# W_v centred before the K moments, held-back constants, spread weight loads and last row sums through TensorE in a transformer layer on 8 cores

**Trace summary.** One profiled execution on the slowest core, in us unless ns is written; L12 is line 12 of the kernel. 1 busy time (PEld: TensorE's weight loads), 2 busy tenths in 40 slices (PEclk: granted clock), 3 DMA queues, 4 the chain that ended last, 5 costly groups with the idle time before them and its releaser, 6 DMA issues.

```text
span 2421.1 us, 31984 instructions; the slowest of 8 cores (2405.3 to 2421.1 us)
## 1 busy us (share of the span) xinstructions
PE 2322.5 (96%) x11284; PEld 1019.3 (42%) x11284; DVE 835.9 (35%) x1503; ACT 595.0 (25%) x756; POOL 78.3 (3%) x148
## 2 busy tenths in 40 slices
PE   5899999999878799999999999999999999999999
PEld 2344444444333244444444444444444444444444
DVE  3442246666552145333333332111233333333011
ACT  2344347777663232011111110000111111110000
POOL 1000000000000000000000000000000000000000
PEclk9999999999988899999999999999999999999999
DMA  9524111212554740324432245677124432244872
GB/s 158 102 35 70 18 27 37 55 38 46 106 89 86 178 139 14 68 49 83 83 63 51 52 78 109 166 163 172 36 48 83 83 63 51 52 79 75 193 155 88
DMA packets 59592, 202.33 MB, mean 84 GB/s; under 512 B 10512, under 2 KB 14992, under 8 KB 51248
## 3 DMA queue, kind: packets, MB, share of 16 engines
q0 software_dynamic: 23808, 139.99, 33.2%
q1 hardware_dynamic: 35632, 60.29, 8.0%
HBM read 314.75 MB, written 25.49 MB: 141 GB/s over the span
## 4 chain that ended last, share of the span: by engine, by line
PE 86%; DMA 7%; DVE 4%; issue 2%; ACT 1%; DVEq 0%; SPq 0%; ACTq 0%; POOL 0%; POOLq 0%
PE pq L341 86%; DMA wc_rl<-linv_d 2%; DMA dw_ev<-xo_oc 1%; DMA wc_lt<-lrow_d 1%; DMA lrow_d<-wc_l 1%; DMA linv_d<-wc_lr 1%; DMA pp_xlnown<-x_tiles 0%; DMA wkv_wk<-wk_h 0%; DVE pp_acat L993 0%; DVE wkv_wv L824 0%; DVE wc_acc L968 0%; DVE wc_acc L972 0%; DVE wc_qv L940 0%; ACT wc_p L1228 0%; DVE pq L846 0%
## 5 line engine op out<-in xcount | busy, mean ns | idle before, releaser
L341 PE MATMUL pq<-dv_xln,dw_wsl 128*128 128x512 bf16 x3584 | 810.1, 379 | 0.1
L341 PEld LDWEIGHTS pq<-dv_xln,dw_wsl 128*128 128x128 bf16 x3584 | 350.2, 98 | 424.3 <-issue 3.5
L1228 ACT ACTIVATE ds_s<-pq 128x512 bf16<-128x512 f32 x224 | 122.2, 595 | 1131.8 <-PE pq L341 1131.8
L341 PE MATMUL pq<-dx_x2s,dw_wsl 128*128 128x512 bf16 x1792 | 390.4, 379 | 1.7 <-DVE ds_x L1163 1.4
L1228 ACT ACTIVATE wc_p<-pq,gl_nb 128x1024 bf16<-128x1024 f32 (+4 forms) x288 | 296.4, 1042 | 121.8 <-PE pq L341 119.2
L1163 DVE TENSOR_TENSOR ds_x<-ds_s,pq 128x512 bf16<-128x512 bf16 x108 | 74.3, 688 | 650.3 <-PE pq L341 643.4
L341 PEld LDWEIGHTS pq<-dx_x2s,dw_wsl 128*128 128x128 bf16 x1792 | 174.8, 98 | 214.4 <-issue 4.5
L341 PE MATMUL pq<-wc_p,pp_V 128*128 128x512 bf16 (+3 forms) x576 | 165.4, 370 | 21.9 <-DVE wc_acc L970 13.4
L1194 DVE TENSOR_TENSOR dx_stg<-pq,dx_stg 128x512 f32<-128x512 f32 x64 | 41.7, 687 | 331.4 <-PE pq L341 301.9
L341 PE MATMUL pq<-dp_c,dw_wsl 128*128 128x512 bf16 x512 | 149.5, 379 | 1.7 <-DVE dp_d L1121 1.7
L341 PE MATMUL pq<-pp_xlnown,wc_wq 128*128 128x512 bf16 x512 | 147.5, 384 | 2.2 <-DVE wc_q L915 2.2
(11 more groups left out here) (160 smaller groups left out, 1548.2 us busy)
## 6 DMA issues: line engine op xcount, KB each, us to landing
dw_wsl<-w_h POOLq DMA_DIRECT2D x56, 1216.0 KB, 9.4
dw_wsl<-w2b_h POOLq DMA_DIRECT2D x16, 960.0 KB, 10.5
dw_wsl<-w2a_h POOLq DMA_DIRECT2D x16, 896.0 KB, 9.8
wa_xr<-x_tiles POOLq DMA_DIRECT2D x6, 2048.0 KB, 15.7
wc_wq<-wq_h POOLq DMA_DIRECT2D x16, 512.0 KB, 5.9
wc_rl<-linv_d SPq DMA_DIRECT2D x16, 512.0 KB, 5.0
dw_ev<-xo_oc SPq DMA_DIRECT2D x32, 256.0 KB, 4.1
wo_w<-wo_h POOLq DMA_DIRECT2D x16, 512.0 KB, 13.2
```

Source lines behind the costliest of these rows:

```text
L341: return e.matmul(out, w, x, start=start, stop=stop, skip_group_check=True)
L1228: return e.activation(out=out, in_=src, func=func, **kw)
```

**Timings so far.**

| what | value |
|---|---|
| time, median of 3 runs | 2418.31 us |
| time of the profiled execution | 2422.6 us |
| its span on the slowest core (core 1) | 2421.1 us |
| spans of the eight cores | 2405.3 to 2421.1 us |
| busy over the span: TensorE, VectorE, ScalarE | 96%, 35%, 25% |

**Task.**

```python
x = x + attn(layernorm(x))   # x: (2, 4096, 2048)
x = x + ffn(layernorm(x))
# attn
q = x @ wq + bq; k = x @ wk + bk; v = x @ wv + bv     # 16 heads of 128; k, v: 4 heads
scores = einsum("bqhgd,bkhd->bhgqk", q, k) / sqrt(128) # causal
out = softmax(scores) @ v  ->  out @ wo + bo
# ffn: 8 experts, 2 of them per token (rank 32); W1, W3: 7168 x 2048, W2: 2048 x 7168
x2 = silu(x @ W1.T + lora1_e) * (x @ W3.T + lora3_e)
out = sum_k rw_k * (x2_k @ W2.T + lora2_e(x2_k))
```

**Patch.** In the front, the sums of W_v are put before and after the matmuls of the first moments, the centring of W_v comes ahead of the first chunk's K output on VectorE, the first V product starts on the first centred quarter of W_v, and ScalarE squares the second chunk before it writes the first chunk's K. Four constants are loaded at the start; the V bias waits for the first x tile, and eleven others, the gate's weights among them, wait for the third x tile; the gate's column sums move behind the K and V stage.

In the later part, W_o tiles 0 to 5 are loaded one by one during heads 4 to 12 in place of all at once before head 12, tiles 8 to 15 at intervals of four score pairs in heads 14 and 15, the first four FFN slabs after every third output product, and the next four residual tiles before the FFN slabs. The last head's row sums go from the copied sums through two TensorE products with selector constants, then Ln and Exp(-x) on ScalarE, into the tile that normalises. The diff is cut to this core; constants, arenas and names of semaphores are left out.

```diff
...
@@ -260,11 +267,11 @@
             if j == 0:
                 return p
             if j == 1:
-                return 5 + p
+                return 4 + p
             return 5 * j - 1 if p == 0 else 5 * j + p
 
         def n_ksq(j):
-            return 4 if j == 0 else 39 if j == LASTK else 5 * j + 5
+            return 8 if j == 0 else 39 if j == LASTK else 5 * j + 5
 
         def ln_rows(j):
             return rs_t[j % 2]
@@ -302,7 +309,7 @@
             return ((g - 1) * NPR + JN + 1 + g - 1) % 2 if g else 1
 
         def o_bank(m):
-            return (pb[7], pb[0], pb[1], pb[2])[m] if m < 4 else pb[7 if m % 2 == 0 else 4]
+            return (pb[7], pb[0], pb[1])[m] if m < 3 else pb[7 if m % 2 == 0 else 4]
 
         ln2_at = {17: (1,), 19: (2,), 21: (3,), 23: (4,), 24: (5,), 26: (6,), 27: (7,), 28: (8,), 29: (9,)}
         nmr, rsb = rbb[:, 0:TD], rbb[:, TD:2 * TD]
@@ -391,10 +398,11 @@
             def v_mm(j, sub):
                 n = j * 4 + sub
                 e.wait_ge(*x_sem(j, 3))
-                e.wait_ge(S['wv_ctr'], 4)
                 if n >= 2:
                     e.wait_ge(S['v_out'], n - 1)
                 for hc in range(NCH):
+                    if n == 0 and hc % 4 == 0:
+                        e.wait_ge(S['wv_ctr'], hc // 4 + 1)
                     i = mm(c_v[sub % 2][:, 0:512], x_view(j)[:, hc, sub * 128:(sub + 1) * 128],
                            wv_sb[:, hc * 512:(hc + 1) * 512], hc == 0, hc == NCH - 1)
                 i.then_inc(S['v_pe'], 1)
@@ -405,31 +413,33 @@
                 for hc in range(4 * p, 4 * p + 4):
                     i = mm(c_v[0][:, 0:512], onb_sb, wk_sb[:, hc * 512:(hc + 1) * 512], hc == 0, hc == NCH - 1)
             i.then_inc(S['wk_sum'], 1)
-            e.wait_ge(S['dC1'], d_c1)
-            for hc in range(NCH):
-                i = mm(pb[5][0:32, 0:1], wgt_sb[:, hc * 32:(hc + 1) * 32], ocf_sb, hc == 0, hc == NCH - 1)
-            i.then_inc(S['nsw_pe'], 1)
+
+            def wv_sum(p):
+                e.wait_ge(S[f'dV{p}'], 16)
+                for hc in range(4 * p, 4 * p + 4):
+                    i = mm(c_v[1][:, 0:512], onb_sb, wv_sb[:, hc * 512:(hc + 1) * 512], hc == 0, hc == NCH - 1)
+                if p == 3:
+                    i.then_inc(S['wv_sum'], 1)
+
             for p in range(4):
                 for kv in range(NKV):
                     k_mm(0, kv, 4 * p, 4 * p + 4)
                 sums(0, p)
+            wv_sum(0)
+            wv_sum(1)
             moments(0)
-            e.wait_ge(S['nsw'], 1)
-            for p in range(4):
-                e.wait_ge(S[f'dV{p}'], 16)
-                for hc in range(4 * p, 4 * p + 4):
-                    i = mm(c_v[1][:, 0:512], onb_sb, wv_sb[:, hc * 512:(hc + 1) * 512], hc == 0, hc == NCH - 1)
-            i.then_inc(S['wv_sum'], 1)
+            wv_sum(2)
+            wv_sum(3)
             for j in range(NCK):
                 if j:
                     for kv in range(NKV):
                         k_mm(j, kv)
-                        if kv == 0:
+                        if j == 1 and kv == 0:
+                            k_norm(0)
+                        if kv == (1 if j == 1 else 0):
                             moments(j)
                 for sub in range(4):
                     v_mm(j, sub)
-                    if j == 0 and sub == 0:
-                        k_norm(0)
                     if j < LASTK:
                         sums(j + 1, sub)
                     if j and sub == 1:
...
@@ -470,7 +482,7 @@
             def scores(h, j):
                 kv, n, r = h // 4, h * NPR + j, s_slot(h, j)
                 if n == 0:
-                    e.wait_ge(S['k_out'], 4 * NCK)
+                    e.wait_ge(S['nsw'], 1)
                 elif n == 1:
                     e.wait_ge(S['qn'], 1)
                 elif j == JN + 1 and h + 1 < NH:
@@ -537,12 +549,12 @@
                     e.wait_ge(S['norm'], NH - 1)
                     if m == 0:
                         e.wait_ge(S['q_out'], 4 * NH)
-                    elif m < 4:
+                    elif m < 3:
                         e.wait_ge(S['exp'], NH * NPR)
+                    elif m == 3:
+                        e.wait_ge(S['acc'], 5 * NH)
                     elif m == 4:
                         e.wait_ge(S['xres'], 1)
-                    elif m == 5:
-                        e.wait_ge(S['acc'], 5 * NH)
                     else:
                         e.wait_ge(S['xres'], m - 1)
                 if hi == NH:
@@ -556,7 +568,12 @@
             q_mm(0, 0, 0, NCH)
             e.wait_ge(S['kmax'], 2)
             e.wait_ge(S['rs'], 3 * NCK)
+            e.wait_ge(S['dC1'], d_c1)
             mm(st_b[:, 0:NKV], onf_sb, kmc[:, 1:5], True, True).then_inc(S['kmax_pe'], 1)
+            e.wait_ge(S['k_out'], 4 * NCK)
+            for hc in range(NCH):
+                i = mm(pb[0][0:32, 0:1], wgt_sb[:, hc * 32:(hc + 1) * 32], ocf_sb, hc == 0, hc == NCH - 1)
+            i.then_inc(S['nsw_pe'], 1)
             q_mm(0, 1, 0, NCH)
             q_mm(1, 0, 0, NCH)
             q_norm(0)
@@ -580,6 +597,11 @@
             outputs(NH - 1, NPR - 2)
             outputs(NH - 1, NPR - 1)
             o_mm(0, 6, NH - 1)
+            e.wait_ge(S['exp'], NH * NPR)
+            e.wait_ge(S['l_sb'], NH)
+            e.wait_ge(S['dS'], 32)
+            mm(pb[2][:, 0:512], sela_sb, l_sb, True, True)
+            mm(pb[3][:, 0:512], selb_sb, l_sb, True, True).then_inc(S['lb_pe'], 1)
             for m in range(1, 4):
                 o_mm(m, 0, NH - 1)
 
...
@@ -854,6 +881,8 @@
                 n = 4 * j + sub
                 e.wait_ge(S['v_pe'], n + 1)
                 e.wait_ge(S['rtok'], 2 * j + 2)
+                if n == 0:
+                    e.wait_ge(S['dBv'], 16)
                 e.scalar_tensor_tensor(V_sb[:, n * 512:(n + 1) * 512], c_v[sub % 2][:, 0:512],
                                        rtok[j % 2][:, sub:sub + 1], bvr_sb, op0=ALU.mult, op1=ALU.add).then_inc(S['v_out'], 1)
 
@@ -882,14 +911,9 @@
 
             centre(wk_sb, c_v[0], 'wk_sum', 'wk_ctr')
             e.memset(nsw, 0.0).then_inc(S['nsw_z'], 1)
-            e.wait_ge(S['nsw_pe'], 1)
-            e.wait_ge(S['nsw_z'], 1)
-            e.tensor_scalar_mul(nsw[0:32, 0:1], pb[5][0:32, 0:1], -1.0).then_inc(S['nsw'], 1)
             moments(0)
-            for kv in range(NKV):
-                k_out(0, kv)
+            centre(wv_sb, c_v[1], 'wv_sum', 'wv_ctr')
             std_column(0)
-            centre(wv_sb, c_v[1], 'wv_sum', 'wv_ctr')
             for j in range(NCK):
                 if j:
                     for kv in range(NKV):
@@ -903,7 +927,10 @@
                     std_column(j)
                 for sub in range(4):
                     v_out(j, sub)
-                    if sub == (1 if j else 0):
+                    if j == 0 and sub < 2:
+                        k_out(0, 2 * sub)
+                        k_out(0, 2 * sub + 1)
+                    if sub == (1 if j else 3):
                         k_norm(j)
 
             def q_evac(g, half):
...
@@ -995,20 +1025,24 @@
                 i.then_inc(S['norm'], 1)
 
             e.wait_ge(S['k_max'], NCK)
+            e.wait_ge(S['dC1'], d_c1)
             e.reduce_max(kmc[:, 0:1], kmx, axis=AXX).then_inc(S['kmax'], 1)
             e.wait_ge(S['kmax'], 1)
             e.tensor_scalar_mul(kmc[:, 1:5], sel4_sb, kmc[:, 0:1]).then_inc(S['kmax'], 1)
             e.wait_ge(S['kmax_pe'], 1)
             e.tensor_copy(kmax, st_b[:, 0:NKV]).then_inc(S['kmax'], 1)
+            e.wait_ge(S['nsw_pe'], 1)
+            e.wait_ge(S['nsw_z'], 1)
+            e.tensor_scalar_mul(nsw[0:32, 0:1], pb[0][0:32, 0:1], -1.0).then_inc(S['nsw'], 1)
             q_evac(0, 0)
             q_evac(0, 1)
             e.wait_ge(S['kmax'], 3)
+            q_evac(1, 0)
             q_norm(0)
             q_bound(0)
+            q_evac(1, 1)
             for v in range(3):
                 q_select(0, v)
-            q_evac(1, 0)
-            q_evac(1, 1)
             for h in range(NH):
                 g = h + 2
                 for j in range(NPR):
@@ -1043,7 +1077,6 @@
             o_evac(NH - 1, 'B')
             l_copy(NH - 1)
             o_evac(NH - 1, 2)
-            l_recip(NH - 1)
             normalise(NH - 1)
 
             def apply(tt, q):
@@ -1262,6 +1295,8 @@
             for p in range(4):
                 squares(0, p)
             moments(0)
+            for p in range(4):
+                squares(1, p)
             for kv in range(NKV):
                 k_out(0, kv)
             for j in range(NCK):
@@ -1274,9 +1309,7 @@
                         if kv >= 1:
                             k_out(j, kv - 1)
                     k_out(j, NKV - 1)
-                else:
-                    squares(1, 0)
-                if j < LASTK:
+                if 0 < j < LASTK:
                     for sub in range(3):
                         squares(j + 1, sub + 1)
 
@@ -1300,6 +1333,12 @@
```

(79 more changed lines are left out.)

**Outcome.** The kernel now needs 1.3% less time.

The changed kernel takes 2387.13 us (median of 4 runs, 2386.65 to 2388.22) against 2417.84 us before (2416.75 to 2419.1): ratio 0.9873, 95% interval 0.9861 to 0.9885, a gain of 31 us. Forecast were 2361 us, in a range of 2345 to 2384, so the direction was right and the gain, 57 us, almost twice too large. In the profiled execution the slowest core is now core 3, with a span of 2385.6 us, where it was core 1 with 2421.1 us.

What follows compares the result with a forecast made beforehand. The prediction took TensorE (96% busy) to bound the kernel, so only its idle time and slow clock could be won: 2418 - 12 (front) - 45 (later part) = 2361 us, range 2345 to 2384.

Steps and rivals of the forecast that it cites:

- 45 from the later part: Attention and output projection: of 60 us in TensorE waits and slow clock, 45 expected back, as some transfers still compete.
- one load at a time should leave about a fifth: Attention's later heads: accumulator-copy waits of 13.4 and 6.1 us, during W_o load bursts, should fall to about a fifth.
- The front, 12 us: Before and during the first V products: earlier W_v centring, shorter queues and a steadier clock should gain 12 us.
- the 9 us that were forecast: Front: of TensorE's 13.33 us idle until W_v is centred, about 9 us should go.
- the 3 us taken for shorter queues and the clock: Front: shorter queues ahead of W_k and x and a clock that stays up add perhaps 3 us.
- The last head's row sums, 5.3 us hidden: End of attention: products with selectors make the last head's 5.3 us HBM trip short enough to hide.
- The residual tiles, 20.8 us: Output projection: waits of 13.6 and 7.2 us stand behind one 35.78 us residual tile, now loaded before the FFN slabs.
- The clock, about 14 us: Later part: clock of 0.53 to 0.90 around the waits costs about 14 us more, counted in the 60 us.
- The strongest way to the other side: Heads 4 to 15: spread W_o loads cost TensorE some 3 us each, projection still starves; about 2440 us; slower 0.03.

**Why the prediction was wrong in size and right in direction.**

Forecast were 2361 us, 57 us of gain: 12 from the front and 45 from the later part. The changed kernel takes 2387.1 us, a gain of 31.

The main cause of the gain is that large transfers and small urgent ones collide less. Undoing single parts shows it: with the FFN slabs again issued together and ahead of the residual tiles the kernel took 2397.5 to 2400.3 us and the output projection 13.3 us more on the median core; with W_o loaded in two bursts again it took 2391.9 to 2393.0 us and attention 8.0 us more; with the old front 2396.4 to 2399.5 us, and the first score came 4.8 us later.

The main cause of the miss is the loads of the last eight W_o tiles, which the change puts into heads 14 and 15 (of 0 to 15): with six of them left out the kernel took 2369.9 and 2371.7 us. The second cause is a front that gives back most of its lead.

- **The W_o loads, "one load at a time should leave about a fifth" of 19.5 us: failed.** TensorE's waits for the accumulator copies, 19.5 us on core 1 before, were to fall to about 4 us; 11.0 us are left on core 3 and 7.8 to 11.0 on the eight cores. For tiles 0 to 5, loaded one at a time and 25 us or more apart (the last of them in head 13), the step held: the trip of head 11, which their burst had held up, is back to 11.0 us in the table below. Tiles 8 to 15 overwrite the input of the Q products and are loaded after the last of these. The timeline of GpSimd on core 3 after the change shows the first six of them four to five microseconds apart:

```profile
...
674.20 0.53 POOL L1457 DMA_DIRECT2D wo_w<-wo_h  x1 [24.77 <-PE pq L348]
678.58 0.53 POOL L1457 DMA_DIRECT2D wo_w<-wo_h  x1 [3.85 <-PE pq L348]
...
692.80 0.53 POOL L1457 DMA_DIRECT2D wo_w<-wo_h  x1 [4.45 <-PE pq L348]
697.69 0.53 POOL L1457 DMA_DIRECT2D wo_w<-wo_h  x1 [4.37 <-PE pq L348]
712.18 0.53 POOL L1457 DMA_DIRECT2D wo_w<-wo_h  x1 [13.96 <-PE pq L348]
716.95 0.53 POOL L1457 DMA_DIRECT2D wo_w<-wo_h  x1 [4.24 <-PE pq L348]
...
```

  In that stretch (680 to 700 us, core 1) the transfer engines are busy for 0.68 of the time, at 131 GB/s. Each head's row sums make four hops through HBM in the same time. The trip of head 13 took 27.2 us on core 1 before the change (first and last hop: start, length, what; from 695.59 to 717.75 + 5.05):

```profile
...
695.59 6.36 DMA lrow_d<-wc_l
...
717.75 5.05 DMA wc_rl<-linv_d
...
```

  After the change it took 21.0 us on core 3, and 13.1 us on core 4 with six of the eight loads left out. The table has the time from the issue of a trip's first hop to the issue of its last, lowest and highest of the eight cores, us:

| | head 11 | head 13 | head 14 |
|---|---|---|---|
| before | 17.5 to 19.8 | 20.5 to 22.2 | 5.9 to 7.2 |
| the change with W_o in two bursts again | 17.5 to 19.0 | 21.5 to 23.0 | 6.1 to 7.3 |
| after | 11.0 | 12.2 to 13.2 | 11.6 to 13.1 |
| after, six W_o loads left out | 11.0 | 9.3 | 5.9 to 7.3 |

  So spacing the last eight loads shortened the trip of head 13 and doubled that of head 14, which the burst had left alone. With the six loads left out the waits for accumulator copies fell to 0.5 to 2.1 us, the wait of 2.5 us (core 3) before the first W_o product, for the normalisation of head 14, was gone, and attention fell from 406.7 to 393.3 us on the median core. The loads need not stand there: the first product that reads one of these eight tiles, the ninth, starts after 761.77 us on core 3, 88 us after the first of them was issued. No run loaded them later, where they would meet the slabs and residual tiles. The Trainium skill, "DMA: Bandwidth & Descriptors", section "Queues, rings and completion order", says that each transfer engine takes turns between its queues and drains a whole packet of one before it switches; that fits a last hop of head 13 of 5.6 to 8.0 us beside the loads and 3.4 to 4.0 us without, though no run here looked at single packets.

- **The front, 12 us: mis-sized, 3.6 us at the first score.** The first V product did start 11.9 us sooner on the median core (64.9 to 53.0), as forecast. Then the lead went in three steps. That product goes at the pace of the centring, 2.2 us for a quarter: TensorE's waits for the centring fell from 13.3 us (core 1) to between 5.7 and 6.9 us, and not by the 9 us that were forecast. In the second chunk the moments were moved behind a second K product; the VectorE chain behind them (LayerNorm of the own tiles between the K outputs) lets ScalarE square the third x tile only late, and TensorE waits 5.5 us for that, where it waited 2.1; the sixteen matmuls behind the wait take 5.56 instead of 3.63 us. At the first V product of the third chunk 4.9 us of the lead are left. And the stretch from the last V product to the first score, in which the gate's sums now stand, grew from 14.2 to 15.4 us on every core. With the moments back behind the first K product the wait was 2.1 us and the first score came another 5.0 us sooner. The prediction followed the lead to the first V product and not to the next place where another engine's chain ends last. Of the 3 us taken for shorter queues and the clock, the first K product shows 1.8 (26.2 to 24.4 us).

- **The last head's row sums, 5.3 us hidden: right as far as the trace shows.** No wait for the last normalisation is left on the slowest core; the 2.5 us that carry the same name stand before the first W_o product and belong to head 14. This part was not undone by itself.

- **The residual tiles, 20.8 us: right in kind.** On core 3, 6.3 + 1.3 us are left, on core 0 1.3. The prediction put all 20.8 us behind the one tile that took 35.78 us to land; by the timeline before the change that tile, landed at 807.12 us, ended only the wait of 6.5 us. The one of 10.6 us had ended at 796.35 us behind another residual tile, and 3.0 us at 771.37 us, before either. What is left differs from core to core: the projection takes 146.0 us on one and 155.9 on another. With the slabs spaced twice as wide the waits for residual tiles were 1.3 us on every core, so slabs, residual loads and stores do still collide, as the prediction held.

- **The clock, about 14 us: about half came back.** By the prediction's own sum (busy time times the missing share of the granted clock), 6.9 us are left on core 3 from 620 to 840 us and 6.2 on core 1, most of it from 700 to 740 us, behind the waits that are left. With the six W_o loads left out the granted clock from 676 to 730 us is 1.00 on all cores.

- **The strongest way to the other side, the trips of heads 4 to 15 slower by the spread loads: did not occur as forecast, and yet did at head 14.** There the trip went from 6 to 12 us. From 330 to 620 us the waits that the trace names are under 2 us on cores 0, 3 and 5.

On the median core 36.6 us of the 57 came, so 20.4 are missing; the two shortfalls that runs priced, 13 us of attention and 5 us of front, make 18 of them. Most of the rest of the 26 us between 2361 and 2387 us lies in the slowest core, on which the forecast was worked out: over four executions of the changed kernel it ends 9.5 us behind the median core on average, over eleven of the kernel before 5.1 us. What makes the cores differ more is not shown.

**What to carry to other kernels.**

Follow a lead past the wait that it removes, to the next place where another engine's chain ends last; here 11.9 us at one product were 4.9 us two chunks later and 3.6 us at the first score. Before spreading bulk loads, work out the share of the transfer engines that they take in the window they are given, and what else is under way there: eight tiles in two heads kept 0.68 of them busy, and a short chain of dependent hops took 18 to 21 us beside them where it took 13 without six of them, and the next one, which the burst had spared, took twice as long. Look up too when a load is first needed, before choosing the window. Small urgent transfers go ahead of the bulk ones, by what triggers them and not by luck: the order and the spacing of slabs and residual tiles were together worth 13 us of a stage.

**What the runs showed of the hardware.**

Eight cores with the same program differ by up to 18.6 us in one execution (2368.1 to 2386.7), and which one is slowest changes: in the four runs of the changed kernel it was core 3, 0, 0 and 4 (spans of 2371.0 to 2385.6 us in the profiled one). Fast cores need 146 to 150 us for the output projection and slow ones 152 to 156; with the slabs spaced wider all needed 153 to 156, held by one other wait. So a stage that only some cores lose time in costs the whole metric, and a core's gain is not the kernel's: over eleven executions of the kernel before, on two chips, and four of the changed one the median core gained 36.8 us and the slowest 32.4. The two cores of a neighbouring pair (0 and 1, 2 and 3, and so on) lie further apart than cores do otherwise: by 10.5 us on average in the changed kernel, where the average over all ways of pairing the eight cores is 7.6 us, and by 6.6 against 4.7 us in the kernel before. Which of the two is slower changes from execution to execution; why, no run shows.

A short wait can cost more than its own length. With the wait of 5.6 us for the squares in it, the stretch from 100 to 120 us of core 1 has a granted clock of 0.83, a mix of the levels of 1.2 and 2.4 GHz, after 1.00 in the stretch before; on core 3 the sixteen matmuls behind that wait took 5.56 us, and 3.63 at full clock. With the moments earlier in the second chunk the same wait was 2.07 us, and the same sixteen matmuls took 3.63 us.
